# Attention and item logits on eight cores: the first block's keys by feature tile, the second block ahead of the query weights, products of ones at first

## The edit

Block 0 is loaded and split into high and low parts by single feature tiles k, and so is Ue, whose loads now all go through ScalarE's queue. The 48 matmuls of block 0 run with k outermost, into four banks at once. Block 1 is loaded before We and in halves; its first three output tiles go to the two banks of the logits and one of the scores, its last to the fourth bank of the keys, after all four tanh of block 0. The queries are formed after two tiles of block 1, in the other bank of the scores. The scores of block 0 come after all of block 1's keys, and those of block 1 wait for the four tanh of block 1. Ahead of everything TensorE does 20 products of a 128x128 matrix of ones. VectorE splits block 1 before it copies the queries; from block 2 on all goes as before.

```diff
@@ -23,6 +23,7 @@
 WIDTH = 512
 RING = 6
 FILLERS = 2
+WARM_UP = 20
 def attention_rank(nc, x_l, last_l, we_l, ue_l, ve_l, items_l, items_end, hist, out):
@@ -145,12 +146,13 @@
         logit_ps = ctx.enter_context(nc.psum_tensor("logit_ps", [P, 2, 512], F32))
         ue_loaded = [sem(f"ue_loaded{k}") for k in range(KT)]
+        x_first = [sem(f"x_first{k}") for k in range(KT)]
         we_loaded = sem("we_loaded")
         ve_loaded = sem("ve_loaded")
         last_loaded = sem("last_loaded")
         hist_loaded = sem("hist_loaded")
         x_loaded = [sem(f"x_loaded{s}") for s in range(X_SLOTS)]
-        x_first_half = sem("x_first_half")
+        x_second_half = sem("x_second_half")
         item_loaded = [[sem(f"item_loaded{s}_{part}") for part in range(2)] for s in range(RING + 3)]
         products_made = sem("products_made")
         ones_set = sem("ones_set")
@@ -200,6 +202,22 @@
         WHERE_STEPS, SIDE_STEPS = 14, 6
+        splits = [[slice(k, k + 1) for k in range(KT)]]
+        splits += [[slice(0, KT // 2), slice(KT // 2, KT)]] * (STEPS - 1)
+        splits_before = [sum(len(of) for of in splits[:t]) for t in range(STEPS + 1)]
+        loads_of = [t // X_SLOTS + (t % X_SLOTS != 0) for t in range(STEPS)]
+        def key_bank(t, m):
+            if t == 1 and m < 2:
+                return logit_ps[:, m, 0:COLS]
+            if t == 1 and m == 2:
+                return score_ps[:, 1, 0:COLS]
+            return k_ps[:, m, 0:COLS]
         def cols_of(c):
             return slice(c * WIDTH, c * WIDTH + widths[c])
@@ -255,15 +273,14 @@
                     sp.dma_start(items[slot][:, k, :, 0:w], source[:, k]).then_inc(item_loaded[slot][part], 16)
+            for k in range(KT):
+                sp.dma_start(x[0][:, k], x_l[0, :, k]).then_inc(x_first[k], 16)
             for n, k in enumerate((slice(0, KT // 2), slice(KT // 2, KT))):
-                sp.dma_start(x[0][:, k], x_l[0, :, k]).then_inc(x_loaded[0] if n else x_first_half, 16)
-            for m in range(1, KT):
-                w = slice(m * P, (m + 1) * P)
-                sp.dma_start(ue_raw[:, :, w], ue_l[:, :, w]).then_inc(ue_loaded[m], 16)
-            sp.dma_start(we_raw[:], we_l).then_inc(we_loaded, 16)
+                sp.dma_start(x[1][:, k], x_l[1, :, k]).then_inc(x_second_half if n else x_loaded[1], 16)
             sp.dma_start(cat[:, KT:2 * KT], last_l).then_inc(last_loaded, 16)
             sp.dma_start(ve[:], ve_l).then_inc(ve_loaded, 16)
-            for t in range(1, X_SLOTS):
+            sp.dma_start(we_raw[:], we_l).then_inc(we_loaded, 16)
+            for t in range(2, X_SLOTS):
                 load_x(t)
             queue = [(t - X_SLOTS + 1.9, load_x, t) for t in range(X_SLOTS, STEPS)]
@@ -368,20 +385,20 @@
         @block.scalar
         def _(act):
-            first = slice(0, P)
-            act.dma_start(ue_raw[:, :, first], ue_l[:, :, first]).then_inc(ue_loaded[0], 16)
-            halves = (slice(0, KT // 2), slice(KT // 2, KT))
+            for k in range(KT):
+                act.dma_start(ue_raw[:, k], ue_l[:, k]).then_inc(ue_loaded[k], 16)
             def split_x(t, n):
-                if t == 0 and n == 0:
-                    act.wait_ge(x_first_half, 16)
+                if t == 0:
+                    act.wait_ge(x_first[n], 16)
+                elif t == 1 and n == 1:
+                    act.wait_ge(x_second_half, 16)
                 else:
-                    act.wait_ge(x_loaded[t % X_SLOTS], (t // X_SLOTS + 1) * 16)
+                    act.wait_ge(x_loaded[t % X_SLOTS], loads_of[t] * 16)
                 if t >= 2:
                     act.wait_ge(keys_made, (t - 1) * KT)
-                k = halves[n]
+                k = splits[t][n]
                 nc.scalar.activation(x_hi[t % 2][:, k], x[t % X_SLOTS][:, k], ACT.Copy).then_inc(x_hi_made, 1)
             def lower_weighted(t):
@@ -419,7 +436,7 @@
                 for g in range(STEP_ROWS):
                     cols = slice(g * S, (g + 1) * S)
                     row = t * STEP_ROWS + g
-                    made = nc.scalar.activation(th[:, m, cols], k_ps[:, m, cols], ACT.Tanh,
+                    made = nc.scalar.activation(th[:, m, cols], key_bank(t, m)[:, cols], ACT.Tanh,
                                                 bias=q_t[:, m, row:row + 1])
                 made.then_inc(tanh_made, 1)
@@ -431,19 +448,15 @@
                 nc.scalar.activation(weighted[:], th[:, 0], ACT.Copy,
                                      scale=ve[:, 0:1]).then_inc(weighed_first, 1)
-            def split_ue(m):
-                w = slice(m * P, (m + 1) * P)
-                act.wait_ge(ue_loaded[m], 16)
-                nc.scalar.activation(ue_hi[:, :, w], ue_raw[:, :, w], ACT.Copy).then_inc(ue_hi_made, 1)
+            def split_ue(k):
+                act.wait_ge(ue_loaded[k], 16)
+                nc.scalar.activation(ue_hi[:, k], ue_raw[:, k], ACT.Copy).then_inc(ue_hi_made, 1)
             act.wait_ge(ones_set, 1)
             nc.scalar.activation(ones[:], ones_f[:], ACT.Copy).then_inc(ones_set, 1)
-            for k in range(2):
+            for k in range(KT):
                 split_x(0, k)
-                if k == 0:
-                    split_ue(0)
-            for m in range(1, KT):
-                split_ue(m)
+                split_ue(k)
             act.wait_ge(ve_loaded, 16)
             for t in range(STEPS):
                 if t > 0:
@@ -489,12 +502,10 @@
         @block.vector
         def _(dve):
-            halves = (slice(0, KT // 2), slice(KT // 2, KT))
             def split_x(t, n):
-                dve.wait_ge(x_hi_made, t * 2 + n + 1)
-                k = halves[n]
+                dve.wait_ge(x_hi_made, splits_before[t] + n + 1)
+                k = splits[t][n]
                 nc.vector.tensor_tensor(x_lo[t % 2][:, k], x[t % X_SLOTS][:, k], x_hi[t % 2][:, k].bitcast(F32),
                                         ALU.subtract).then_inc(x_lo_made, 1)
@@ -557,30 +568,29 @@
                 dve.wait_ge(products_made, n + 1)
                 nc.vector.tensor_copy(logits[:, cols_of(c)], logit_ps[:, n % 2, 0:widths[c]]).then_inc(logits_out, 1)
-            def split_ue(m):
-                w = slice(m * P, (m + 1) * P)
-                dve.wait_ge(ue_hi_made, m + 1)
-                nc.vector.tensor_tensor(ue_lo[:, :, w], ue_raw[:, :, w], ue_hi[:, :, w].bitcast(F32),
+            def split_ue(k):
+                dve.wait_ge(ue_hi_made, k + 1)
+                nc.vector.tensor_tensor(ue_lo[:, k], ue_raw[:, k], ue_hi[:, k].bitcast(F32),
                                         ALU.subtract).then_inc(ue_lo_made, 1)
-            split_x(0, 0)
-            split_ue(0)
-            split_x(0, 1)
-            for m in range(1, KT):
-                split_ue(m)
+            for k in range(KT):
+                split_x(0, k)
+                split_ue(k)
+            for n in range(2):
+                split_x(1, n)
             dve.wait_ge(q_made, KT)
-            nc.vector.tensor_copy(q_t[:], logit_ps[:, 0, 0:KT * B].rearrange("p (m b) -> p m b", m=KT)) \
+            nc.vector.tensor_copy(q_t[:], score_ps[:, 0, 0:KT * B].rearrange("p (m b) -> p m b", m=KT)) \
                 .then_inc(q_copied, 1)
             dve.wait_ge(ve_loaded, 16)
             most = slice(0, (STEPS - 2) * STEP_ROWS)
             for t in range(STEPS):
                 if t > 0:
                     fold_weighted(t - 1)
-                if t + 1 < STEPS:
+                if 0 < t < STEPS - 1:
                     split_x(t + 1, 0)
                 if t > 0:
                     split_folded(t - 1)
-                if t + 1 < STEPS:
+                if 0 < t < STEPS - 1:
                     split_x(t + 1, 1)
                 if t == STEPS - 1:
                     normalise(0, most)
@@ -641,23 +651,43 @@
         @block.tensor
         def _(pe):
+            def first_keys():
+                hi, lo = x_hi[0], x_lo[0]
+                for k in range(KT):
+                    pe.wait_ge(x_hi_made, k + 1)
+                    pe.wait_ge(ue_hi_made, k + 1)
+                    for n, (weights, moving) in enumerate(((ue_hi, hi), (ue_hi, lo), (ue_lo, hi))):
+                        if n == 1:
+                            pe.wait_ge(x_lo_made, k + 1)
+                        if n == 2:
+                            pe.wait_ge(ue_lo_made, k + 1)
+                        for m in range(KT):
+                            made = nc.tensor.matmul(key_bank(0, m), weights[:, k, m * P:(m + 1) * P], moving[:, k],
+                                                    start=(k == 0 and n == 0), stop=(k == KT - 1 and n == 2))
+                            if k == KT - 1 and n == 2:
+                                made.then_inc(keys_made, 1)
             def keys(t, m):
-                if t > 0:
+                if t > 2:
                     pe.wait_ge(tanh_made, (t - 1) * KT + m + 1)
-                else:
-                    pe.wait_ge(ue_hi_made, m + 1)
```

(37 more changed lines are left out.)

## What the kernel has to compute

```python
q = last_memory @ We.T                                   # (512, 512)
k = einsum('bsh,ih->bsi', all_memory, Ue)                # (512, 200, 512)
score = einsum('bsh,h->bs', tanh(q[:, None, :] + k), Ve[0])
attn = softmax(score, axis=1)
ctx = einsum('bs,bsh->bh', attn, all_memory)
logits = concatenate([ctx, last_memory], axis=1) @ item_matrix_transpose   # (512, 12500)
logits[rows, mask] = -1e9
return softmax(logits, axis=1)
```

## Baseline

| what | value |
|---|---|
| median of 3 runs | 411.12 us (410.68 to 411.78) |
| the profiled execution | 411.85 us, span 410.0 us |
| TensorE matmuls busy | 380.8 us, 93% of the span |
| VectorE busy | 280.3 us, 68% |
| ScalarE busy | 239.2 us, 58% |
| chain that ended last | TensorE 85%, DMA 10%, VectorE 2% |
| TensorE idle before its first key matmul | 10.6 us |

### Profiler output for the unedited kernel

The page is one execution under the profiler, slowest core; times in us unless marked ns, Lnnn a source line. Parts: engine busy times, 40 slices in busy tenths (PEclk is TensorE's granted clock), DMA queues, the critical chain, the costliest instruction groups (busy, mean ns, idle before and its releaser), DMA issues.

```text
span 410.0 us, 6255 instructions; the slowest of 8 cores (408.6 to 410.0 us)
## 1 busy us (share of the span) xinstructions
PE 380.8 (93%) x2020; PEld 318.1 (78%) x2020; DVE 280.3 (68%) x842; ACT 239.2 (58%) x581; POOL 88.1 (21%) x104
## 2 busy tenths in 40 slices
PE   0999999999999999999999999999999999999930
PEld 0999797997997979979979799799799894333210
DVE  1379777787787786886886858859969988222250
ACT  3377575675775766866856668668657764122230
POOL 3073011011122113232211313212414331000000
PEclk9999999999999999999999999999999999999985
DMA  7999799999733632337346372374484569999938
GB/s 168 322 330 266 229 289 320 325 286 328 256 132 125 202 126 56 107 129 216 105 142 200 117 247 87 123 237 126 136 254 120 188 183 288 310 338 344 329 103 250
DMA packets 19457, 86.48 MB, mean 211 GB/s; under 512 B 5568, under 2 KB 7776, under 8 KB 13024
## 3 DMA queue, kind: packets, MB, share of 16 engines
q1 hardware_dynamic: 16368, 81.75, 62.7%
q0 software_dynamic: 2384, 3.23, 3.5%
q10 hardware_dynamic: 672, 1.10, 1.1%
HBM read 81.26 MB, written 4.81 MB: 210 GB/s over the span
## 4 chain that ended last, share of the span: by engine, by line
PE 85%; DMA 10%; DVE 2%; ACT 1%; issue 0%; DVEq 0%; SPq 0%
PE k_ps L660 69%; PE logit_ps L689 13%; DMA items<-items_l 8%; DMA ue_raw<-ue_l 2%; PE score_ps L672 2%; PE logit_ps L699 1%; DVE logits L639 1%; DVE x L536 1%; ACT logits L475 0%; ACT x_hi L385 0%; DVE logits L616 0%; ACT ue_hi L437 0%; DVE neg_max L528 0%; ACT attn L410 0%; PE score_ps L732 0%
## 5 line engine op out<-in xcount | busy, mean ns | idle before, releaser
L660 PE MATMUL k_ps<-x_hi,ue_hi 128*128 128x400 f32 x512 | 177.8, 347 | 10.6 <-ACT x_hi L385 10.6
L660 PE MATMUL k_ps<-x_lo,ue_hi 128*128 128x400 f32 x512 | 177.2, 346 | 0.0
L660 PE MATMUL k_ps<-x_hi,ue_lo 128*128 128x400 f32 x512 | 177.1, 346 | 0.0
L422 ACT ACTIVATE th<-k_ps,q_t 128x200 f32<-128x200 f32 x256 | 92.3, 421 | 63.5 <-PE k_ps L660 63.4
L660 PEld LDWEIGHTS k_ps<-x_hi,ue_hi 128*128 128x128 f32 x512 | 96.5, 189 | 18.8 <-ACT ue_hi L437 10.6
L519 DVE SCALAR_TENSOR_TENSOR weighted<-th,ve,weighted 128x400 f32<-128x400 f32 x96 | 62.1, 647 | 56.4 <-ACT weighted L431 41.2
L660 PEld LDWEIGHTS k_ps<-x_hi,ue_lo 128*128 128x128 f32 x512 | 97.1, 190 | 0.0
L660 PEld LDWEIGHTS k_ps<-x_lo,ue_hi 128*128 128x128 f32 x512 | 96.5, 188 | 0.0
L345 POOL DMA_INDIRECT mask_bias<-masked_const,where x50 | 51.2, 1024 | 184.5 <-DMA mask_bias<-masked_const,where 178.4
L689 PE MATMUL logit_ps<-items,cat 128*64 128x512 f32 (+1 forms) x416 | 87.4, 570 | 2.3 <-DMA items<-items_l 1.9
L536 DVE CUSTOM_DVE_ANT_0 x<-x,attn 128x200 f32<-128x200 f32 x256 | 83.2, 380 | 0.7 <-ACT attn L410 0.6
(11 more groups left out here) (62 smaller groups left out, 148.5 us busy)
## 6 DMA issues: line engine op xcount, KB each, us to landing
items<-items_l SPq DMA_DIRECT2D x48, 1024.0 KB, 12.9
x<-x_l SPq DMA_DIRECT2D x31, 800.0 KB, 5.6
mask_bias<-logits POOLq DMA_DIRECT2D x1, 1562.5 KB, 16.7
mask_now<-mask_bias POOLq DMA_DIRECT2D x12, 128.0 KB, 3.2
probs_out<-logits SPq DMA_DIRECT2D x2, 768.0 KB, 9.1
we_raw<-we_l SPq DMA_DIRECT2D x1, 1024.0 KB, 11.6
items<-items_end SPq DMA_DIRECT2D x4, 212.0 KB, 17.2
probs_out<-logits ACTq DMA_DIRECT2D x1, 821.0 KB, 7.7
```

The lines of the kernel that those rows point to most:

```text
L422: made = nc.scalar.activation(th[:, m, cols], k_ps[:, m, cols], ACT.Tanh, bias=q_t[:, m, row:row + 1])
L660: made = nc.tensor.matmul(k_ps[:, m, 0:COLS], weights[:, k, w], moving[:, k], start=(k == 0 and n == 0), stop=(k == KT - 1 and n == 2))
```

## Timing with the edit

The edit hardly moved the run time (+0.48%).

The changed kernel is slower: 412.83 and 413.19 us against a median of 410.9 us of the kernel before measured beside it, ratio 1.0048 with a 95% interval of 1.0028 to 1.0069, that is 1.2 to 2.8 us. Runs in which the cores of a die (cores 0 to 3, 4 to 7) were granted a lower clock are left out of every time and ratio here, and so are such cores in what is read from traces. The later versions were measured in two later series on two chips, in which the kernel before took 411.97 and 412.72 us in the median; each ratio is to the kernel before in the same series, and its one trace is from the first series.

What follows compares the result with a forecast made beforehand. TensorE was taken to bound the kernel, from 10.6 us on. A gain of 4.7 us at the start against 5.6 us of new waits made it some 0.6 to 0.9 us slower: 411.8 us, range 409.4 to 413.8.

Steps and rivals of the forecast that it cites:

- The faster start: Start of TensorE: real work effectively from 7.2 instead of 11.9 us, a gain of 4.7 us.
- the slow clock: From 10.50 to 13.40 us eight matmuls ran that need 1.5 us at full rate, so 1.3 us go there.
- The new waits: TensorE idle in the first blocks, waiting for tanh and scores: a loss of 5.6 us in all.
- the tanh of block 0: Block 0's last tanh comes some 3.8 us later, TensorE has one 2.2 us feature tile to do: 1.6 us idle.
- its folded scores: Block 0's folded scores need 3.9 us more, TensorE has 2.2 us of work: 1.7 us idle.
- those of block 1: ScalarE and VectorE run late for the second block's scores, which come about 2.3 us after TensorE asks.
- The sum: Loss of 5.6 us against gain of 4.7 us: net some 0.6 to 0.9 us slower.
- The way to the end: Later item loads wait for products, so what the start gains or loses should reach the end unchanged.
- no change as the likeliest case: Kernel time within 0.3% of the kernel before, chance 0.42.
- the case that had been given 0.35: The changed kernel is slower, beyond the 0.3% band, chance 0.35.
- The way to a faster time: Ones end by 5.5 us, second block's wait covered, third wait gone too: 408.9 us; chance of faster 0.23.

## Looking back

### Why the prediction was right in its cause and off in its sizes

**The main cause.** The change made the kernel slower, 1.0048 times the time before (1.0028 to 1.0069), because it puts the queries behind one and a half blocks of keys. The first tanh needs them, and from their start a nearly fixed series (the queries themselves, their copy, four tanh, the folding, then the same for block 1) runs through ScalarE and VectorE to the first products: 22.1 to 22.5 us on all eight cores of the changed kernel. The kernel before has 25.9 to 26.0 us there, all of it TensorE's own work, so its queries at 16.8 us lead to products at 42.7, and the change's at 22.4 us to products at 44.6. The series is shorter, but it starts 5.6 us later. Three versions that differ only in this order and in when We is loaded settle it, each against the kernel before measured beside it: queries behind two tiles of block 1, ratio 1.0048 and products at 44.6 us; behind one tile, with the same loads, 1.0009 (0.9998 to 1.0019) and 42.7 us; right behind block 0 with We loaded ahead of block 1, 0.9943 (0.9924 to 0.9962) and 40.8 us. With the queries right behind block 0 and We still loaded late the ratio was 1.0034 (1.0015 to 1.0054): on six of eight cores TensorE waited 1.3 to 2.9 us for We, its granted clock fell to 0.50, and the gain was lost there.

**The faster start.** It was forecast at 4.7 us: real work at full rate from 7.2 us instead of effectively 11.9. On the slowest core the first key came at 8.11 us, since the products of ones took 7.1 us, not 6.2: the spacing of their starts was the slow one, 0.21 us, until 6.5 us, where the forecast had 3 us of it. And the sum had no term for block 1's own parts, of which the low parts of the first half were ready only at 18.0 us: a new wait of 1.06 us. So the gain was 11.9 - 8.1 - 1.1 = 2.7 us. This is the step that failed: its size, and in it that the loads were taken to be ahead of TensorE all the way. The products of ones were credited with 1.3 us for the slow clock. Without them the queries came 0.1 us later on the core whose parts were ready first, about 1 us later on two others, and about 2.2 us later, counted from its first key, on one whose parts came late. Added alone to the kernel before, they gave no gain that the two runs show, since the queries there then wait for We or the last memory, or the clock falls in a wait.

**The new waits.** Forecast: 1.6 us for the tanh of block 0, 1.7 for its folded scores, 2.3 for those of block 1, 5.6 in all. Measured: 1.49, 1.81 and 1.02 us, 4.3 in all. The mechanism was right and the first two sizes too; the third was mis-sized by 1.3 us: the scores of block 1 started 16.0 us after the queries' end (26.3 to 42.3), and TensorE's work with its two earlier waits filled 15.0 of them (until 41.3).

**The sum.** Forecast at the first products: 0.6 to 0.9 us late. Measured: 2.3 us between the slowest cores (46.15 to 48.49), 1.9 in the mean. The measured terms are 2.7 us of gain and 4.3 of waits, and the rest, about 0.7 us, fits what the first matmul behind each wait loses (the score products took 0.42 us instead of 0.18, twice) and the 8.97 us, not 8.74, of block 0's keys. The forecast had the gain 2.0 us too large and the waits 1.3 us too large; that the two errors went against each other is luck, and the time came out nearer than its terms.

**The way to the end.** It was said that what the start gains or loses reaches the end unchanged. The times agree with that: the changed kernel's products start 1.9 us later and its time is 2.0 us longer (1.2 to 2.8), and with We loaded and the queries formed first they start 1.85 us earlier and the time is 2.4 us shorter (1.6 to 3.1). The spans of single traces show less: 1.3 us in the mean for the changed kernel. There TensorE waited 1.3 us for late items before and 0.7 after, and the last load in the queue, asked for 2.5 us later, took 29.6 instead of 30.8 us and landed 1.2 us later, so on this path part of the delay was taken up. Whether all of it passes is open.

**The outcome.** 411.8 us were forecast, 0.9 above the kernel before, with no change as the likeliest case; measured were 412.8 and 413.2, inside the range of 409.4 to 413.8, but slower by 0.5%, the case that had been given 0.35. The lost microsecond is that of the faster start. The way to a faster time, products of ones that end by 5.5 us and the second block's wait covered, did not occur: they ended at 8.1 us. Little was to be had by it, as an estimate: in the version without them the first parts were ready at 6.9 us at the earliest, and with 8.7 us of block 0's keys, 4.4 of two tiles and 22.1 of the series behind them the products start at 42.1, 0.6 us ahead of the kernel before.

### What to carry to other kernels

When the bound engine is started earlier by moving work about, look for the product that another engine's first long series waits for, and move that forward first; here the place of 32 small matmuls, and for the last of the three the load of their weights, decided between 0.5% slower, equal and 0.6% faster. A reordering at the start needs its loads reordered with it, or the engine meets a new wait, and a wait of two or three microseconds can cost several more through the clock. Price such a change by the interval from the producer to the first shared milestone on each engine, not by the idle time that it removes.

### What the runs showed of the hardware

The interval from the start of the queries to the first products was 22.12 to 22.45 us on the 28 cores that are read here of the four versions in which ScalarE and VectorE bound it (with 0, 20 or 40 products of ones, and with the queries a tile earlier): a series bound by those engines repeats to a few tenths of a microsecond, while the first parts of one kernel, the one without ones, were ready between 6.9 and 9.6 us by core.

At the start the first keys came at 0.33 us each without the ones and at 0.18 with them. The granted clock reads 1.00 in both, so this slow start shows in the spacing of the matmuls alone. The Trainium skill (TensorE: Matmul & The Clock Gate, Part 1) says that the lower level is the default and that activity releases it. The spacing agrees.

With the queries right behind block 0 and We loaded late, TensorE's clock fell to its lower level (0.50 granted, 1.2 of 2.4 GHz) after waits of 1.3 to 2.9 us behind block 0's keys on six of eight cores, and on the slowest it stayed there from 23 to 29 us through unbroken work; waits of 0.5 and 1.0 us at the same place did not lower it. In the changed kernel it stayed at 1.00 over waits of 1.5, 1.7 to 1.8 and 1.0 to 1.1 us within 13 us on seven cores. On core 0 it fell behind the second of them, after 1.77 us, as this window shows (us, busy of PE, PEld, DVE, ACT and POOL, granted clock, DMA share, GB/s):

```profile
34.00:38.00 4.00, 3.44 (x13) 3.46 (x14) 3.51 (x8) 3.37 (x12) 0.00 (x0) 0.69 0.99 229
```

That core's third wait vanished in the slower work, and its interval was 22.45 us, 0.2 to 0.3 longer than on the others. With the queries a tile earlier one core kept 1.00 over a wait of 1.98 us, and in the kernel before with products of ones alone three cores kept it over 2.0 to 2.9 us and four lost it after 2.7 to 3.4, one after 1.6. How long an idle stretch a core bears is not settled by these runs.
